# Stacking two heads' score operands to 128 rows, moving a weight scale to GpSimd, and moving the second scores into q's projection

## What was changed

Two heads are stacked: q's high and low part of each of two heads fill 128 rows, so a head takes 64 columns of `q_row` and not 128, and ScalarE writes the high part once. The keys become a zero-filled block layout, in which the rows of one head meet only that head's columns; a pair of heads takes two accumulating matmuls of 154 columns (high and low of q with the keys' high, and q's high with the keys' low). Each tile has one DMA transpose where it had two, and GpSimd clears all of `keys` at the start. From the fourth unit on GpSimd makes the weight's scale right behind the product of the unit before, and VectorE makes its inverse one step later, between the first maximum and the first shift. The second scores stand ahead of the last quarter of q's projection.

```diff
-        keys = sb("keys", [STACK, 4, GROUPS * BATCH * KEYS], F16)
-        q_row = sb("q_row", [P, HEADS * P], F16)
-        queries = sb("queries", [P, HEADS, P], F16)
+        keys = sb("keys", [P, 2, 2, 2, GROUPS * BATCH * KEYS], F16)
+        q_row = sb("q_row", [P, HEADS * PAIR], F16)
+        q_parts = q_row[:].rearrange("p (h s d) -> p h s d", s=2, d=DH)
+        queries = sb("queries", [P, HEADS // 2, P], F16)
...
         def stack_keys(eng, place, heads):
-            half = kTl if place == 1 else kTh
+            half, product, part = ((kTh, 0, 0), (kTl, 1, 0), (kTh, 0, 1))[place]
             for i in heads:
-                eng.dma_start(keys[place * DH:(place + 1) * DH, i, :], half[i * DH:(i + 1) * DH, :]).then_inc(keys_stacked, 16)
+                rows = slice((2 * (i % 2) + part) * DH, (2 * (i % 2) + part + 1) * DH)
+                eng.dma_start(keys[rows, product, i // 2, i % 2, :], half[i * DH:(i + 1) * DH, :]).then_inc(keys_stacked, 16)
...
             def turn_q(t):
                 sp.wait_ge(q_lo, t + 1)
-                for h in range(2):
-                    wait_past(sp, scores, 2 * t - 1 + h)
-                    heads = slice(h * HEADS // 2, (h + 1) * HEADS // 2)
-                    sp.dma_start_transpose(queries[:, heads, :], q_row[:, heads.start * P:heads.stop * P]).then_inc(q_turned[h], 16)
+                wait_past(sp, scores, 2 * t)
+                sp.dma_start_transpose(queries[:], q_row[:]).then_inc(q_turned, 16)
...
-            nc.gpsimd.memset(q_parts[:, :, len(PLACES), :], 0.0).then_inc(zeroed, 1)
+            nc.gpsimd.memset(keys[:], 0.0).then_inc(zeroed, 1)
...
                 wait_past(pool, wT_lo, u)
+                if scale_of_next:
+                    pool.wait_ge(w_amax_done, u + 2)
                 nc.gpsimd.tensor_tensor(blocks(w_q[:]), blocks(w_x[:]), block_scalars(w_out[:, a, :], WBLK), ALU.mult).then_inc(w_q_done, 1)
+                if scale_of_next:
+                    nc.gpsimd.tensor_scalar(w_scale[:], w_amax[:], 1 / 6, 1e-12, ALU.mult, ALU.max).then_inc(w_scale_done, 1)
...
-                weight_round(t + 1, 1 - a, t + 3 if norm else None)
+                weight_round(t + 1, 1 - a, t + 3 if norm else None, past(t, 1) and (not isinstance(t, int) or t + 2 <= TILES))
...
-                nc.scalar.activation(q_parts[:, :, 0:2, :], by_head(ring[r]).unsqueeze(2).broadcast_to([P, HEADS, 2, DH]),
+                nc.scalar.activation(q_parts[:, :, 0, :], by_head(ring[r]),
                                      ACT.Copy, scale=Q_FACTOR).then_inc(q_hi, 1)
...
                 p_low(t - 1, 1)
                 softmax_max(t, 0)
+                if past(t, 2):
+                    weight_inverse(t + 1, 1 - a)
                 softmax_shift(t, 0)
...
                 weight_amax(t + 2, a, j + 1)
-                weight_scale(t + 2)
-                weight_inverse(t + 2, a)
...
                 for g in (2 * h, 2 * h + 1):
-                    for i in range(4):
-                        key0 = (BATCH * g + b) * KEYS
-                        last = nc.tensor.matmul(score_ps[:, g % 2, i * KEYS:(i + 1) * KEYS], queries[0:STACK, 4 * g + i, :],
-                                                keys[:, i, key0:key0 + KEYS], start=True, stop=True)
+                    key0 = (BATCH * g + b) * KEYS
+                    for pair in range(2):
+                        heads = score_ps[:, g % 2, pair * 2 * KEYS:(pair + 1) * 2 * KEYS].rearrange("p (i k) -> p i k", k=KEYS)
+                        for product in range(2):
+                            last = nc.tensor.matmul(heads, queries[:, 2 * g + pair, :],
+                                                    keys[:, product, pair, :, key0:key0 + KEYS], start=(product == 0), stop=(product == 1))
...
-                project_q(slot(a, Q_JOB))
+                project_q(slot(a, Q_JOB), chunks=range(0, 3))
                 score(t, a, 1, b)
+                project_q(slot(a, Q_JOB), chunks=range(3, KC))
                 p_transpose(t, 0)
```

More of the change, by code:

```diff
@@ L138 @@
 TURNED = 2 * 16
-PLACES = ("h", "h", "l")
-STACK = len(PLACES) * DH
-KEYS_STACKED = 4 * len(PLACES) * 16
+PAIR = P // 2
+KEYS_STACKED = 4 * 3 * 16
 def attention(nc, A, K, sem):
@@ L154, in attention @@
         Wqh, Wql, Woh, Wol = (sb(n, [P, KC, D], F16) for n in ("Wqh", "Wql", "Woh", "Wol"))
-        keys = sb("keys", [STACK, 4, GROUPS * BATCH * KEYS], F16)
-        q_row = sb("q_row", [P, HEADS * P], F16)
-        q_parts = q_row[:].rearrange("p (h s d) -> p h s d", s=P // DH, d=DH)
-        queries = sb("queries", [P, HEADS, P], F16)
+        keys = sb("keys", [P, 2, 2, 2, GROUPS * BATCH * KEYS], F16)
+        q_row = sb("q_row", [P, HEADS * PAIR], F16)
+        q_parts = q_row[:].rearrange("p (h s d) -> p h s d", s=2, d=DH)
+        queries = sb("queries", [P, HEADS // 2, P], F16)
         Vh, Vl = (sb(n, [P, BATCH, 2, BLKS * SLOTS, VW], F16) for n in ("Vh", "Vl"))
@@ L241, in attention @@
         q_ps, q_hi, q_lo = sem("q_ps"), sem("q_hi"), sem("q_lo")
-        q_turned = [sem(f"q_turned{h}") for h in range(2)]
+        q_turned = sem("q_turned")
         scores, max_done, shifted, exped = sem("scores"), sem("max_done"), sem("shifted"), sem("exped")
@@ L333, in turn_q @@
                 sp.wait_ge(q_lo, t + 1)
-                for h in range(2):
-                    wait_past(sp, scores, 2 * t - 1 + h)
-                    heads = slice(h * HEADS // 2, (h + 1) * HEADS // 2)
-                    sp.dma_start_transpose(queries[:, heads, :], q_row[:, heads.start * P:heads.stop * P]).then_inc(q_turned[h], 16)
+                wait_past(sp, scores, 2 * t)
+                sp.dma_start_transpose(queries[:], q_row[:]).then_inc(q_turned, 16)
+            sp.wait_ge(zeroed, 1)
             sp.wait_ge(keys_hi, 2)
@@ L412, in weight_divide, with weight_round @@
                                         ALU.mult).then_inc(w_out_done, 1)
-            def weight_round(u, a, rstd_of=None):
+            def weight_round(u, a, rstd_of=None, scale_of_next=False):
                 nc.gpsimd.tensor_scalar(w_abs[:], w_abs[:], 3e38, STEP_MIN, ALU.min, ALU.max).then_inc(w_step_done, 1)
@@ L531, in q_high @@
                 act.wait_ge(q_ps, t + 1)
[L532 to L537, removed]
-                nc.scalar.activation(q_parts[:, :, 0:2, :], by_head(ring[r]).unsqueeze(2).broadcast_to([P, HEADS, 2, DH]),
+                if not is_tile(t, 0):
+                    act.wait_ge(q_turned, 16 * t)
+                nc.scalar.activation(q_parts[:, :, 0, :], by_head(ring[r]),
                                      ACT.Copy, scale=Q_FACTOR).then_inc(q_hi, 1)
@@ L585, in _ @@
             keys_high(1)
+            act.wait_ge(zeroed, 1)
             act.wait_ge(keys_hi, 2)
@@ L768, in q_low @@
                 dve.wait_ge(q_hi, t + 1)
-                nc.vector.scalar_tensor_tensor(out=q_parts[:, :, 2, :], in0=by_head(ring[r]), scalar=Q_FACTOR, in1=q_parts[:, :, 0, :],
+                nc.vector.scalar_tensor_tensor(out=q_parts[:, :, 1, :], in0=by_head(ring[r]), scalar=Q_FACTOR, in1=q_parts[:, :, 0, :],
                                                op0=ALU.mult, op1=ALU.subtract).then_inc(q_lo, 1)
@@ L1014, in x_transpose, with project_q @@
                 transposes(xn[:, a, :], ring[r]).then_inc(xT_ps, 1)
-            def project_q(r, at=slice(0, D)):
-                n = 0
-                for c in range(KC):
+            def project_q(r, at=slice(0, D), chunks=range(KC)):
+                n = 3 * chunks.start
+                for c in chunks:
                     for x, w in ((xTh, Wqh), (xTl, Wqh), (xTh, Wql)):
@@ L1022, in project_q @@
                         n += 1
-                if at.stop == D:
+                if at.stop == D and chunks.stop == KC:
                     last.then_inc(q_ps, 1)
             def score(t, a, h, b):
-                pe.wait_ge(q_turned[h], 16 * (t + 1))
+                if h == 0:
+                    pe.wait_ge(q_turned, 16 * (t + 1))
                 if is_tile(t, 0):
```

## The program it belongs to

```python
def fp4_quant_dequant(x):                       # blocks of 16
    scale = max(|xb|) / 6;  scale = maximum(scale, 1e-12)
    idx = searchsorted(_MID, abs(xb / scale))
    return _GRID[idx] * sign(xb) * scale

q = shape(H @ Wq) * dph ** (-0.5)               # H = layernorm(x)
k, v = shape(T @ Wk), shape(T @ Wv)             # T: 2 x 77 x 512
attn = softmax(einsum('bhqd,bhkd->bhqk', q, k) + ext)
x = x + tanh(g_xattn) * (einsum('bhqk,bhkd->bhqd', attn, v) @ Wo)

gate, y = fp4_linear(LN(x), w_gate), fp4_linear(LN(x), w_up)
x = x + tanh(g_ffn) * fp4_linear(silu(gate) * y, w_down)
```

## Where the time went without the edit

| what | value |
|---|---|
| median of the timed runs | 1077.76 us |
| profiled execution, own time | 1077.89 us |
| its span | 1076.1 us |
| TensorE matmul busy | 1008.0 us, 94% |
| VectorE busy | 909.7 us, 85% |
| ScalarE busy | 533.2 us, 50% |
| GpSimd busy | 465.2 us, 43% |
| GpSimd residual L430, one a tile, first and last start | 76.3 and 369.7 us, 30 intervals, 9.78 us each |
| chain that ended last | down, up and gate products 61%, all in the feed-forward block |

### One profiled run, no edit

How to read it: one execution, slowest core, us unless ns; L and a number is a source line. 1 busy time by engine, 2 the same in 40 slices (tenths; PEclk the granted TensorE clock), 3 DMA queues, 4 the chain that set the end, 5 groups by cost and what they waited for, 6 DMA issues and landing times.

```text
span 1076.1 us, 19421 instructions
## 1 busy us (share of the span) xinstructions
PE 1008.0 (94%) x6372; PEld 535.9 (50%) x6372; DVE 909.7 (85%) x1544; ACT 533.2 (50%) x947; POOL 465.2 (43%) x659
## 2 busy tenths in 40 slices
PE   3878999999999797999999999999999999999998
PEld 3655555555555443444444444444444444444444
DVE  6889999999999768878888888888788878887867
ACT  4768888888888443333433343334333433343221
POOL 3668888878888433222222232233223222322120
PEclk9889999999999998999999999999999999999999
DMA  7766777777774211322232223222322232223213
GB/s 237 127 119 152 170 157 161 156 150 168 152 167 101 46 20 37 70 59 58 46 73 56 56 46 73 65 47 46 73 66 46 47 72 66 46 54 66 66 37 84
DMA packets 278867, 95.22 MB, mean 88 GB/s; under 512 B 262555, under 2 KB 265243, under 8 KB 278837
## 3 DMA queue, kind: packets, MB, share of 16 engines
q1 hardware_dynamic: 277925, 94.59, 41.1%
q10 hardware_dynamic: 912, 0.25, 0.1%
HBM read 21.71 MB, written 8.39 MB: 28 GB/s over the span
## 4 chain that ended last, share of the span: by engine, by line
PE 61%; DVE 1%; ACT 1%; POOL 1%; issue 0%; DMA 0%; SPq 0%; ACTq 0%; DVEq 0%; POOLq 0%
PE down_ps L1684 21%; PE up_ps L1661 20%; PE gate_ps L1661 20%; PE late_ps L1701 1%; DMA hTl<-h_l 0%; DVE h_neg L1500 0%; ACT squares L1346 0%; ACT z L1352 0%; DVE z_x L1456 0%; DVE h_x L1494 0%; POOL f_rstd L1293 0%; SPq L1247 0%; ACT h_h L1381 0%; ACT row L1342 0%; DVE z_amax L1442 0%
## 5 line engine op out<-in xcount | busy, mean ns | idle before, releaser
L1306 POOL TENSOR_TENSOR h_q<-h_neg,h_nscale 128x768 f32<-128x768 f32 (+1 forms) x62 | 99.8, 1610 | 323.4 <-DVE h_neg L1500 323.4
L1661 PE MATMUL gate_ps<-Fh,zTh 128*128 128x512 f16 (+1 forms) x384 | 139.4, 363 | 3.4 <-ACT silu L1369 2.3
L1369 ACT ACTIVATE silu<-gate_ps 128x512 f32<-128x512 f32 (+1 forms) x96 | 53.5, 557 | 178.5 <-PE gate_ps L1661 178.4
L1661 PE MATMUL up_ps<-Fh,zTh 128*128 128x512 f16 (+1 forms) x384 | 139.4, 363 | 2.1 <-DVE h L1477 2.1
L1661 PE MATMUL up_ps<-Fh,zTl 128*128 128x512 f16 (+1 forms) x384 | 139.4, 363 | 0.0
L1661 PE MATMUL gate_ps<-Fl,zTh 128*128 128x512 f16 (+1 forms) x384 | 139.4, 363 | 0.0
L1661 PE MATMUL gate_ps<-Fh,zTl 128*128 128x512 f16 (+1 forms) x384 | 139.4, 363 | 0.0
L1661 PE MATMUL up_ps<-Fl,zTh 128*128 128x512 f16 (+1 forms) x384 | 139.4, 363 | 0.0
L1477 DVE SCALAR_TENSOR_TENSOR h<-up_ps,silu 128x512 f32<-128x512 f32 (+1 forms) x96 | 62.1, 647 | 87.7 <-PE up_ps L1661 86.7
L1684 PE MATMUL down_ps<-Fh,hTh 128*128 128x512 f16 x341 | 130.0, 381 | 4.1 <-DMA hTl<-h_l 4.1
L1684 PE MATMUL down_ps<-Fl,hTh 128*128 128x512 f16 x341 | 130.0, 381 | 0.0
(11 more groups left out here) (222 smaller groups left out, 2484.6 us busy)
## 6 DMA issues: line engine op xcount, KB each, us to landing
w_raw<-in_units SPq DMA_DIRECT2D x33, 256.0 KB, 2.7
X<-in_x SPq DMA_DIRECT2D x32, 256.0 KB, 3.1
out_x<-X SPq DMA_DIRECT2D x32, 256.0 KB, 2.3
X<-in_Wk SPq DMA_DIRECT2D x2, 512.0 KB, 8.0
X<-in_Wq SPq DMA_DIRECT2D x2, 512.0 KB, 9.6
X<-in_Wv SPq DMA_DIRECT2D x1, 1024.0 KB, 10.6
X<-in_Wo SPq DMA_DIRECT2D x1, 1024.0 KB, 11.1
queries<-q_row SPq DMA_TRANSPOSE x64, 3.3
```

Source lines behind the costliest of these rows:

```text
L1306: nc.gpsimd.tensor_tensor(blocks(h_q[:, halves[i]]), blocks(h_neg[:, halves[i]]), block_scalars(h_nscale[:, half_blocks[i]], half_blocks[i ...
L1369: nc.scalar.activation(silu[:, i, 0:width(c)], gate_ps[i][:, 0:width(c)], ACT.Silu, scale=1 / (X_SCALE * W_SCALE)).then_inc(S["silu"], 1)
L1661: last = nc.tensor.matmul(dst[:, 0:width(c)].rearrange("p (u n) -> p u n", n=P), x[:, a, at], w[:, units + first:units + first + count, k, :],
```

## Forecast, written ahead of the run

VectorE set the attention stage's pace; its 0.72 us a tile would become waiting for GpSimd, whose added 0.75 us met 0.74 us of slack. So the period stayed and the forecast was 1077.0 us, range 1071.0 to 1083.0.

## Timing with the edit

Change in run time: +1.4%.

The changed kernel takes 1092.38 us (median of four runs, 1092.31 to 1094.88) against 1077.83 us (four runs of the kernel before, 1077.31 to 1078.03), a ratio of 1.0141 with an interval of 1.0124 to 1.0159. The profiled execution took 1092.36 us with a span of 1090.3 us.

What follows compares the result with a forecast made beforehand.

Steps and rivals of the forecast that it cites:

- The ring: Attention stage: GpSimd's list, closed through VectorE's inverse, was to close at 9.77 to 9.8 us a tile, the period before.
- VectorE's relief: Attention stage: moving the weight's scale off VectorE frees 0.72 us a tile, 21 us over 29 tiles if nothing else bound.
- its trip: GpSimd, weight's product to next divide: scale, VectorE's inverse and three hand-overs take 0.88 us, not 0.13: 0.75 us more a tile.
- The slack: GpSimd's waits before the mean (0.60 us) and variance (0.30 us), less plain issue: 0.74 us a tile against added work.
- The scores: TensorE: score matmuls stream twice the columns, a few tenths of a microsecond, while it waits for VectorE; off the ring.
- The warning: Slower case: scale and hand-overs 0.2 us more, or later square's sum; 29 tiles add 6 us, 1083.5 us; chance 0.30.

## Review

### Why the prediction was wrong

The prediction was about no change, 1077.0 us in a range of 1071 to 1083 us. The kernel took 1092.38 us against 1077.83 us.

**The main cause.** Making the weight's scale on GpSimd, behind the weight's product, closes a ring through GpSimd's whole list and VectorE's inverse, and that ring, lengthened by two collisions with VectorE, is 0.65 us longer than the old tile (10.53 against 9.88 us in two regular tiles). The ring is a loop of waits: GpSimd's divide needs VectorE's inverse, the inverse needs the scale, and the scale stands on GpSimd behind the product of the unit before. Moving the scale alone, on the kernel of before, took 1093.52 us; putting it back alone, with all the rest of the change kept, took 1078.38 us. GpSimd's residual addition runs once a tile; its starts over 30 intervals, the short last tiles among them, are 9.78 us apart before, 10.29 in the changed kernel, 10.29 with the scale moved alone and 9.80 with it put back.

**VectorE's relief: right, and worth nothing.** The prediction had VectorE set the pace, and 0.72 us a tile taken from it and turned into waiting for GpSimd. VectorE's busy time from 100 to 150 us fell from 48.26 to 40.35 us, which is 9.5 and 8.5 us for a tile of 9.88 and of 10.54 us, and it waits 0.43 us a tile for the scale. By the trace of the kernel before, some 0.50 us of the 0.72 us was no work of VectorE's: its scale took 0.68 us where the shortest took 0.18 us. This was read from the trace and not tested.

**The ring: right in kind, its trip mis-sized.** The stretch from the weight's product to the next divide was to grow by 0.75 us: a scale, an inverse and three hand-overs. It grew by 0.90 us, from 1.16 to 2.06 us. From the scale's start to the divide's one tile took 0.79 us (156.90 to 157.69), where the estimate has 0.80 us, and the next 1.03 us (167.35 to 168.38). With the scale one instruction earlier on GpSimd, ahead of the weight's product, so that VectorE can make the inverse while GpSimd multiplies, the kernel took 1078.8 us.

**The slack: its sum left out what the new order brings.** The step that failed is the one that set the 0.75 us of added work against 0.74 us of waits and called the ring closed at 9.77 to 9.8 us. It took every other GpSimd instruction at its old length. The waits did vanish, and gave back even more, 1.12 us. But 0.94 us came on top that no row of GpSimd's list had announced: the residual grew from 1.28 to 1.64 or 1.78 us and the one-column variance from 0.19 to 0.70 us. Each starts 0.03 to 0.17 us after a VectorE subtraction of 0.68 us whose two operands both lie in SBUF. Before, the residual and its subtraction met the other way round: the residual came first, and VectorE's subtraction stretched to 0.96 us in every second tile (157.10 to 158.06 us), which VectorE paid; the variance met nothing. The sum is 0.90 + 0.94 - 1.12 - 0.07 = 0.65 us a tile; the trip alone, 0.90 - 1.12, would have fitted into the slack. Swapping the subtraction that meets the residual with one that reads PSUM, and nothing else, took the kernel to 1079.63 us. The same sum holds there: the trip stays, one collision of 0.46 us is left, and 0.90 + 0.46 - 1.12 - 0.07 = 0.17 us, where the regular tile was 0.16 us longer than before (10.04 against 9.88).

The Trainium skill, in SBUF — State Buffer, "Who interferes with whom", has it that a VectorE instruction with two SBUF inputs contends with a GpSimd instruction that reads SBUF, and that "Issue order, not op shape, decides who blocks." This case's traces agree on the first: 1.27 us for the residual beside the subtraction that reads PSUM, 1.78 us behind the one that reads SBUF twice. They agree on the second: where the residual had started first it took 1.29 us, and the same subtraction took 0.96 us.

**Either remedy was enough, so the two are not simply additive.** Taking the trip out of the ring gave 13.6 us and moving the collisions 12.75 us, out of a loss of 14.55 us. Neither passed below the kernel of before, and the two together were not run. In both, GpSimd waits for little but the inverse (2.4 us from 100 to 200 us with the scale earlier, 6.2 us with the subtractions swapped), so its list still sets the tile there; with the scale earlier the inverse in turn comes behind a maximum that waits for the scores. With the scale back on VectorE, what sets the tile was not isolated: VectorE is busy 47.81 of 50 us, and ScalarE waits 7.7 us from 100 to 200 us for q's projection, where it waited 2.3 us; the second scores now stand inside that projection.

**The scores: rightly left out of the sum, though not quite free.** Twice the columns, one transpose of half the size and the larger memset were called off the ring. With them kept and the scale put back the ratio to before is 1.0 (0.9985 to 1.0015). A regular tile then takes 10.00 us where it took 9.88.

**The warning did not name what happened.** It feared 0.2 us a tile more from the scale and its hand-overs, or a later sum of squares, and 1083.5 us. The hand-overs came out 0.15 us above the estimate, close to that fear; the 0.94 us of collisions stood nowhere in it, and they made the difference.

### What to carry to other kernels

Before work goes from a full engine to one at 83%, follow the receiver's list round once, with the trip to the other engine and back in it: here a 0.32 us instruction cost 0.90 us at one place in the list, and with it one place earlier the whole kernel was as fast as before (1078.8 us, a ratio of 1.0006 with an interval of 0.9996 to 1.0016). Then ask what the relieved engine will do at those moments. Here a VectorE that was late came second to GpSimd at the residual and paid for that meeting itself; relieved, it came first, and the ring paid. That goes with the relief and not with the trip: with the scale made earlier on GpSimd the residual still took 1665 ns in the median, and with it back on VectorE 1274 ns.

### What the runs showed of the hardware

The length of a GpSimd instruction is not its own. In the tiles read, a product of one column took 0.18 or 0.19 us, and 0.64 to 0.70 us when a VectorE subtraction with two SBUF operands had started up to 0.18 us before; it then ended within 0.05 us of that subtraction. The profile shows this as duration, with no wait in front of it, so the table of waits does not hold it.

The scale that was moved was itself such a case. For the kernel before, the query on its tile gives:

```profile
L783 DVE TENSOR_SCALAR w_scale<-w_amax x33: 183/680/686, 23.3 to 351.4; 128x32 f32<-128x32 f32 x33
```

It takes 0.18 us at its shortest and 0.68 us in the median, and in the tiles read where it takes 0.68 it ends just behind a GpSimd instruction:

```profile
152.29 1.27 POOL L422 TENSOR_TENSOR w_x<-w_x,w_abs 128x512 f32<-128x512 f32 x1
152.92 0.68 DVE L783 TENSOR_SCALAR w_scale<-w_amax 128x32 f32<-128x32 f32 x1
```

These two end at 153.56 and 153.60 us. Most of the 0.72 us that VectorE was relieved of was then waiting for GpSimd, not work; this was read from the trace and not tested.
